# Laying inputs out at launch and loading edge attributes by feature rows

### What is the reference?

```python
h = jnp.maximum(_layernorm(x), 0.0)                       # x: (3125, 128)
# layer 0: edges = edge_attr_16 (50000, 16)
feats = jnp.concatenate([edges, nodes[senders], nodes[receivers]], axis=-1)
h = jax.nn.relu(feats @ msg_w1 + msg_b1)                  # 256 wide
msgs = (h @ msg_w2 + msg_b2) @ msg_w3 + msg_b3
gate = ((relu(msgs @ ag_w1 + ag_b1)) @ ag_w2 + ag_b2) @ ag_w3 + ag_b3
attn = segment_softmax(gate, receivers)
aggr = jax.ops.segment_sum(attn[:, None] * msgs, receivers, n)
u = jnp.concatenate([nodes, aggr], axis=-1)
x = x + (relu(u @ up_w1 + up_b1) @ up_w2 + up_b2) @ up_w3 + up_b3
...
# layer 1: two transformer convolutions (8 heads of 16, then 1 of 128) over the same edges
x = x + conv2(conv1(relu(_layernorm(x))))
```

### What was edited?

The inputs are given to the launch in other layouts: the weights of the first layer packed into two arrays (some already turned), those of the convolutions into one, x and the output by partition, and the attributes also as 16 rows of 50000 edges. The weights and x come in seven loads. The attributes are split by feature rows, in ten blocks, all in the preparation; each part is computed once and stored to its two or three places by one transfer that repeats it. In the edge scoring one load brings 96 rows of 512 consecutive edges for four steps, and the matmul takes each step's 128 columns at an offset read from a new table, attr_at; the turn and the copy are gone, and the skew of TensorE's stages is two pairs shorter. The bias parts are stored by three transfers in the place of twelve, and several stores of the preparation are awaited only at the end of the projection. The output is one store.

```diff
 PARTS = 6
 STACK = PARTS * DE
-STACK_BLOCKS = 8
-STACK_FIRST = 4
+STACK_BLOCKS = 10
 STACK_RING = 3
+GROUPS_OF_EDGES = 8
+GROUP_EDGES = E // GROUPS_OF_EDGES
...
+    def load(self, c, sp, a):
+        sp.dma_start(c.x[:].rearrange("p t d -> p (t d)"), a["x"][:, :]).then_inc(self.s_x, 16)
+        sp.dma_start(self.fold[:], a["fold"][:, :]).then_inc(self.s_fold, 16)
+        for to, of in ((self.rows, "rows"), (self.b_node, "b_node"), (c.w_edge, "w_edge"), (c.first, "first"),
+                       (c.later, "later")):
+            sp.dma_start(to[:], a[of][:, :]).then_inc(self.s_in, 16)
+        self.landed = 16 * 5
...
-            for to, of in w.loads[0::2]:
-                sp.dma_start(to, of).then_inc(w.s_in, 16)
-
-        @block.scalar
-        def _(act):
-            whole = (TILES - 1) * P
-            act.dma_start(c.x[:, 0:TILES - 1, :], a["x"][0:whole, :].rearrange("(t p) d -> p t d", p=P)
-                          ).then_inc(w.s_x, 16)
-            act.wait_ge(w.s_zero, 1)
-            act.dma_start(c.x[0:LAST_ROWS, TILES - 1, :], a["x"][whole:N, :]).then_inc(w.s_x, 16)
-            for to, of in w.loads[1::2]:
-                act.dma_start(to, of).then_inc(w.s_in, 16)
+            w.load(c, sp, a)
...
-                for i in range(4):
-                    sp.dma_start(c.bg_parts[n:n + 1, i, :], bg_part[:, n, :]).then_inc(s_bias, 16)
+                stack.send(sp, c.bg_parts[n:n + 1, :, :], bg_part[:, n:n + 1, :].to_broadcast([1, 4, D]))
...
             sp.wait_ge(s_masked, 1)
-            sp.dma_start(c.mask_dram.rearrange("(r a) m -> r (a m)", a=4),
-                         mask.rearrange("r a m -> r (a m)")).then_inc(s_kept, 16)
+            stack.send(sp, c.mask_dram.rearrange("(r a) m -> r (a m)", a=4), mask[:].rearrange("r a m -> r (a m)"))
             for n in range(2):
-                sp.dma_start(c.reset_dram[n:n + 1, :].rearrange("o (r a) -> (o r) a", a=4),
-                             resets[:, n, :]).then_inc(s_kept, 16)
+                stack.send(sp, c.reset_dram[n:n + 1, :].rearrange("o (r a) -> (o r) a", a=4), resets[:, n, :])
             sp.wait_ge(s_parts, 16 * 9)
-            sp.wait_ge(s_out, 16)
-            sp.wait_ge(s_bias, 16 * 12)
-            sp.wait_ge(s_kept, 48)
...
-            for n in range(STACK_FIRST):
+            for n in range(STACK_BLOCKS):
                 stack.pool_rest(pool, n)
                 stack.pool_low(pool, n)
...
+            for n in range(STACK_BLOCKS):
+                if n + 1 < STACK_BLOCKS:
                     stack.act_high(act, n + 1)
                 stack.act_mid(act, n)
+                stack.act_store(act, n)
                 if n:
-                    stack.act_store(act, n - 1)
-            stack.act_store(act, STACK_FIRST - 1)
+                    stack.act_store_low(act, n - 1)
+            stack.act_store_low(act, STACK_BLOCKS - 1)
...
-            v.tensor_copy(ag3_wide, w.ag3[:].to_broadcast([P, P]))
-            v.tensor_copy(agb2, w.cols[:, 3:4].to_broadcast([P, P])).then_inc(s_flat, 1)
...
+            in_quad = chunk[0:1, :].rearrange("o (q s) -> o q s", s=4)
+            link(v.tensor_tensor(behind_first.rearrange("o (q s) -> o q s", s=4), in_quad,
+                                 in_quad[:, :, 0:1].to_broadcast([1, QUADS, 4]), ALU.subtract))
+            v.tensor_scalar(c.attr_at[:], behind_first, float(P), None, ALU.mult)
...
-            pe.wait_ge(w.s_in, w.landed)
-            for x, ps in ((w.w2, pt[0]), (w.u2, pt[1])):
-                for k in range(2):
-                    for i in range(2):
-                        nc.tensor.transpose(ps[:, (k * 2 + i) * P:(k * 2 + i + 1) * P],
-                                            x[:, i, k * P:(k + 1) * P], c.ident[:])
-            nc.tensor.transpose(pa[:, 0:P], w.ag2[:], c.ident[:]).then_inc(s_turn, 1)
...
-                    if stack is not None:
-                        stack.act_between(act, n - 2)
...
                 q = it * PAIRS + k
-                if messages and k % 2 == 0:
-                    sp_chunk[:] = load_four(nc, SP, c.chunk_at, 2 * q, CHUNKS * P * STACK)
                 if k % 2 == 0:
+                    half = it * (PAIRS // 2) + k // 2
+                    if messages:
+                        chunk = nc.values_load_multi_w_load_instructions(
+                            c.chunk_at[0:1, bass.ds(2 * q, 1)], engines=[SP], min_val=0, max_val=CHUNKS * P,
+                            skip_runtime_bounds_check_because="prepare computes chunks inside their range for any edges")[1][0]
                     need(sp, s_hot, q - PAIRS + 2)
                     if messages:
-                        need(sp, s_aturn, q - PAIRS + 2)
-                    half = it * (PAIRS // 2) + k // 2
+                        need(sp, s_dst, q - PAIRS + 2)
                     sp.dma_start(local[:, k // 2, :], local_rows[bass.ds(half, 1), :].to_broadcast([P, 4 * P])
                                  ).then_inc(s_local[k // 2], 16)
-                if messages:
-                    for j in range(2):
-                        of = c.attr_dram[bass.ds(sp_chunk[k % 2 * 2 + j], P * STACK)]
-                        sp.dma_start(attr[:, k, j, :], of.rearrange("(p d) -> p d", p=P)).then_inc(s_attr[k], 16)
+                    if messages:
+                        of = c.attr_dram[bass.ds(chunk, STACK * E)].rearrange("(r e) -> r e", r=STACK)
+                        sp.dma_start(attr_t[:, k // 2, :], of[:, 0:4 * P]).then_inc(s_attr[k // 2], 16)
...
-            def turn_attr(it, k):
-                q = it * PAIRS + k
-                pe.wait_ge(s_attr[k], 32 * it + 32)
-                need(pe, s_attr_t, q)
-                for j in range(2):
-                    last = nc.tensor.transpose(p_attr[:, j * P:(j + 1) * P], attr[:, k, j, :], c.ident_bf[:])
-                last.then_inc(s_aturn, 1)
+            pe_tile, pe_attr = [], []
 
             def pick(it, k):
                 q, s = it * PAIRS + k, k % 2
                 if k % 2 == 0:
                     pe_tile[:] = load_four(nc, PE, c.tile_at[3 * Q], 2 * q, (TILES - 1) * 3 * Q)
+                    if messages:
+                        pe_attr[:] = load_four(nc, PE, c.attr_at, 2 * q, 3 * P)
+                        pe.wait_ge(s_attr[k // 2], 16 * it + 16)
                 pe.wait_ge(s_hot, q + 1)
                 need(pe, s_sum, q - 1)
-                if messages:
-                    pe.wait_ge(s_attr_t, q + 1)
                 for j in range(2):
                     to = p_dst[s][:, j * Q:(j + 1) * Q]
                     parts = table_flat[:, bass.ds(pe_tile[k % 2 * 2 + j], 3 * Q)]
                     if messages:
-                        nc.tensor.matmul(to, attr_t[:, k, j * P:(j + 1) * P], c.w_stack[:], start=True, stop=False)
+                        edges = attr_t[:, k // 2, bass.ds(pe_attr[k % 2 * 2 + j], P)]
+                        nc.tensor.matmul(to, edges, c.w_stack[:], start=True, stop=False)
...
-                skewed(pe, [(4, gate_hidden), (3, turn_hidden), (2, pick), (0, turn_attr)], 4)
+                skewed(pe, [(2, gate_hidden), (1, turn_hidden), (0, pick)], 2)
...
-                def keep_attr(it, k):
-                    q = it * PAIRS + k
-                    act.wait_ge(s_aturn, q + 1)
-                    need(act, s_dst, q - PAIRS + 1)
-                    nc.scalar.copy(attr_t[:, k, :], p_attr[:, 0:2 * P]).then_inc(s_attr_t, 1)
...
-                skewed(act, [(3, relu_hidden), (3, lambda it, k: store(act, it, k)), (0, keep_attr)], 3)
+                skewed(act, [(0, lambda it, k: store(act, it, k)), (0, relu_hidden)], 0)
...
-                sp.dma_start(out[0:(TILES - 1) * P, :].rearrange("(t p) d -> p t d", p=P),
-                             c.h[:, 0:TILES - 1, :]).then_inc(s_out, 16)
-                sp.dma_start(out[(TILES - 1) * P:N, :], c.h[0:LAST_ROWS, TILES - 1, :]).then_inc(s_out, 16)
-                sp.wait_ge(s_out, 32)
+                sp.dma_start(out[:, :], c.h[:].rearrange("p t d -> p (t d)")).then_inc(s_out, 16)
+                sp.wait_ge(s_out, 16)
...
-        self.rows_in = P - 3
-        self.edges = E // self.rows_in // STACK_BLOCKS
-        rows, edges = self.rows_in, self.edges
-        self.x = st.sb("x", [rows, STACK_BLOCKS, edges, DE])
-        self.rest = st.sb("rest", [rows, 2, edges, DE])
-        self.parts = st.sb("parts", [rows, STACK_RING, edges, STACK], BF16)
-        self.zeros = st.sb("zeros", [P, 2 * STACK], BF16)
+        self.width = GROUP_EDGES // STACK_BLOCKS
+        self.x = st.sb("x", [P, GROUP_EDGES])
+        self.rest = st.sb("rest", [P, 2, self.width])
+        self.hi, self.mid, self.low = (st.sb(n, [P, STACK_RING, self.width], BF16) for n in ("hi", "mid", "low"))
...
+        self.rows = c.attr_dram[0:STACK * E].rearrange("(s p e) -> p s e", s=PARTS, p=P)
...
+    def send(self, sp, to, of):
+        self.sent += 1
+        sp.dma_start(to, of).then_inc(self.s_sent, 16)
...
```

(207 more changed lines are left out.)

73 lines of the change are left out of this document (28 added, 45 removed).

### What does the profiler show before the change?

How to read it: one execution, slowest core, us unless ns; L and a number is a source line. 1 busy time by engine, 2 the same in 40 slices (tenths; PEclk the granted TensorE clock), 3 DMA queues, 4 the chain that set the end, 5 groups by cost and what they waited for, 6 DMA issues and landing times. The chain is left out here.

```text
span 2339.5 us, 54431 instructions
## 1 busy us (share of the span) xinstructions
PE 1748.3 (75%) x11132; PEld 1403.5 (60%) x11133; DVE 1476.8 (63%) x4530; ACT 949.0 (41%) x2663; POOL 1279.0 (55%) x1385
## 2 busy tenths in 40 slices
PE   3269999999995899796667776666664776667773
PEld 1118888888884677583256665555523665555662
DVE  5444555555555999814467777777655677777775
ACT  2243333333333788532244334444332444444332
POOL 2247767677772000010477777777416777777770
PEclk9588999999997999997767567868675556665565
DMA  4249999999994788500455555555214444444441
GB/s 132 105 138 256 269 263 268 266 270 269 270 266 150 222 259 259 161 0 15 136 145 145 143 144 145 147 145 147 69 51 135 135 133 133 132 132 132 133 120 41
DMA packets 271995, 379.07 MB, mean 162 GB/s; under 512 B 101961, under 2 KB 172061, under 8 KB 270757
## 3 DMA queue, kind: packets, MB, share of 16 engines
q0 software_dynamic: 59904, 165.79, 26.6%
q1 hardware_dynamic: 177728, 144.85, 22.6%
q10 hardware_dynamic: 34229, 67.06, 7.8%
HBM read 286.92 MB, written 90.53 MB: 161 GB/s over the span
## 5 line engine op out<-in xcount | busy, mean ns | idle before, releaser
L1237 POOL DMA_INDIRECT edge_got<-gather_dram,edge_index x832 | 804.1, 966 | 259.3 <-issue 224.8
L1300 PE MATMUL edge_sum<-edge_got,edge_sum_hot 128*128 128x136 f32 (+1 forms) x1664 | 437.5, 410 | 238.6 <-DVE edge_got L1419 187.2
L1300 PEld LDWEIGHTS edge_sum<-edge_got,edge_sum_hot 128*128 128x128 f32 x1664 | 348.0, 289 | 281.3 <-issue 266.8
L1001 POOL DMA_INDIRECT score_got<-gather_dram,score_index x416 | 393.6, 946 | 161.2 <-issue 107.8
L1258 PE MATMUL edge_dst<-sums_table,edge_pick_hot 128*128 x2496 | 333.1, 285 | 80.1 <-DVE edge_prod L1361 59.2
L1258 PEld LDWEIGHTS edge_dst<-sums_table,edge_pick_hot 128*128 128x128 bf16 x2496 | 269.6, 130 | 134.2 <-issue 100.7
L1109 DVE TENSOR_TENSOR score_got<-score_dst,score_got 128x512 f32<-128x512 f32 x208 | 144.0, 692 | 264.0 <-PE score_dst L1034 250.9
L1361 DVE TENSOR_TENSOR edge_prod<-edge_dst,edge_got 128x512 f32<-128x512 f32 x208 | 143.6, 690 | 220.7 <-DMA edge_got<-gather_dram,edge_index 200.1
L1331 ACT ACTIVATE edge_away<-keep_node_row,keep_neg_local 128x128 f32<-128x128 f32 x832 | 265.1, 391 | 0.0
L1318 ACT ACTIVATE edge_weight_row<-edge_diff 128x128 f32<-128x128 f32 (+1 forms) x52 | 16.1, 309 | 582.2 <-DVE edge_diff L1408 582.2
L1060 PE MATMUL score_gate<-first_wg,score_hid_t 128*128 128x128 f32 x1664 | 237.0, 286 | 0.7 <-ACT score_hid_t L1082 0.7
(11 more groups left out here) (342 smaller groups left out, 2685.1 us busy)
## 6 DMA issues: line engine op xcount, KB each, us to landing
payload_dram<-score_got ACTq DMA_DIRECT2D x208, 257.0 KB
agg_pay<-payload_dram SPq DMA_DIRECT2D x208, 257.0 KB
edge_pick_hot<-hot_dram SPq DMA_DIRECT2D x208, 128.0 KB
score_local<-local_dram SPq DMA_DIRECT2D x104, 128.0 KB
hot_dram<-score_hot SPq DMA_DIRECT2D x104, 128.0 KB
edge_got<-gather_dram,edge_index POOLq DMA_INDIRECT x832
score_attr<-attr_dram SPq DMA_DIRECT2D x416, 24.0 KB
attr_dram<-stack_parts ACTq DMA_DIRECT2D x8, 1171.9 KB
```

The costliest lines, as they stand in the source:

```text
L1001: nc.gpsimd.indirect_dma_start(got[:, k, j, :], None, c.gather_dram[layer][:, :], bass.IndirectOffsetOnAxis(ap=index[:, k // 2, k % 2 * 2 ...
L1237: nc.gpsimd.indirect_dma_start(got[:, k, j, :], None, c.gather_dram[layer][:, :], bass.IndirectOffsetOnAxis(ap=index[:, k // 2 % 6, at:at ...
L1300: last = nc.tensor.matmul(p_sum[k % 4][:, j * F:(j + 1) * F], sum_hot[:, k // 2 % 4, at * P:(at + 1) * P], got[:, k, j, D:W], start=True, ...
```

### How fast was the old version?

| | |
|---|---|
| median of 3 runs | 2342.71 us |
| lowest, highest | 2340.58, 2349.45 us |
| profiled execution, time | 2341.38 us |
| profiled execution, span | 2339.5 us |
| mean granted TensorE clock | 0.782 |
| PE busy | 1748.3 us (75%) |
| DVE busy | 1476.8 us (63%) |
| POOL busy | 1279.0 us (55%) |
| ACT busy | 949.0 us (41%) |
| HBM read, written | 286.92 MB, 90.53 MB |

### What did the forecast say?

TensorE was taken to pace the edge scoring, with GpSimd's gathers the next limit close by. Gains of 23 (scoring), 7 (loads), 14 (preparation), 20 (projection) and 2 us (output) sum to 66 us, giving 2277 us, range 2258 to 2306.

### What happened to the run time?

Run time went up by 0.52%.

The changed kernel takes 2355.14 us (median of 4 runs, 2353.16 to 2356.93), the kernel before 2341.64 us beside it. The ratio is 1.0052, with a 95% interval of 1.0033 to 1.0071: a little slower, where a gain of 66 us was forecast.

A forecast was written before the change was run, and what follows sets the result against it.

The forecast's parts named there:

- a gain of 66 us: Whole kernel: the sum of five gains, 23 + 7 + 14 + 20 + 2 us, giving 2277 us.
- TensorE's saving in the scoring: Layer 0 edge scoring: two turns off TensorE save 0.16 us a pair; 0.11 us times 208 pairs taken, about 23 us.
- GpSimd's gathers as the next limit: Edge scoring: GpSimd's gather issue and rest limit a pair to 2.50 us; 2.57 us taken with start and drain.
- The way to the other side: Edge scoring: second table and load order make a pair 0.5 us longer, 104 us lost, 2404 us; slower given 0.04.
- the first of the two named: Edge scoring, slower case: TensorE reads a second table of four offsets for every two pairs; no separate size given.
- The other half of that sentence: Edge scoring, slower case: TensorE waits for a load in the same order as its matmuls; no separate size given.
- The loads of the first stage: Kernel start: a few large loads for some forty small ones give back about 7 us of 13.2 us idle.
- The preparation: Preparation: three bias stores for twelve, not awaited there, end it some 14 us earlier, though all ten blocks are split there.
- the forecast's sign: Whole kernel: faster by over 0.5%, given 0.93; within 0.5% had 0.03 and slower by over 0.5% had 0.04.
- The projection: Projection: without splitting between its tiles it needs an estimated 46 us in place of 66, 20 us less.
- The output store: Output: a single store gives about 2 us.

### Why was the prediction wrong?

The main cause: in the edge scoring TensorE has to read a second table of four offsets for every two pairs and to take its attribute columns at computed addresses. With that table left out and the columns fixed, all else as changed, the kernel took 2296.82 us in the place of 2355.14. So this one part costs 58 us, more than the 45 us that everything else in the change gives back.

**TensorE's saving in the scoring: the step that failed.** The forecast took two turns a pair off TensorE, 0.16 us, and had GpSimd's gathers as the next limit, for a gain of 23 us. It counted matmuls and put the second table at nothing: it took the queue that issues them as free. A table read keeps that queue for 0.33 us by the trace. Before, there was one read for two pairs; after, two stand behind each other, and from 300 to 600 us two pairs take 5.69 us in the place of 5.27. The scoring grew from 564 to 603 us: 39 us lost, 62 us off the forecast. The sign was visible ahead: TensorE was busy for 551 of 558 us, so there was hardly any idle time in which more work of its queue could hide. With the read put back, and one computed address of four, the kernel took 2343.96 us; so the read with one address is 47 us of the 58 and the three other computed addresses 11 us. Reading TensorE's table twice in the old kernel, with nothing else changed, cost 25.5 us (2367.93 and 2342.40 us), which shows that the cost needs nothing else of the change. Why a read is worth 0.25 us there and 0.45 us here (47 us over 104 reads) was not tested; the shorter skew and the missing turns of the changed kernel are open as reasons.

**The gain without it.** The forecast took GpSimd's gathers as the next limit, for 23 us. With the table left out, 17 us were gained, between first gather and softmax (563 to 547 us). Gathers came every 1.27 us, where the forecast had read a bare pace of 1.25 us, so GpSimd was near its limit as forecast. But TensorE was still busy for 99.6 of 100 us and the DMA share was 0.99, so it is not shown that GpSimd alone is the next limit.

**The way to the other side was named, with too small a chance.** The forecast said that the second table and the load awaited in TensorE's order could make a pair 0.5 us longer and the time 2404 us, in a case given 0.04. The pairs became 0.21 us longer (5.69 less 5.27, halved), not 0.5, and the mechanism was the first of the two named. It had a price in the trace already: the read of the first table, at least 0.33 us in the same queue, was not looked up. The other half of that sentence, a late load, is ruled out, since the kernel with the same loads and no second table took 2296.82 us and moves 276 GB/s in the place of 246.

**The loads of the first stage: right.** The preparation starts 7.1 us earlier, 7 were forecast.

**The preparation: mis-sized, 14 us forecast, none found.** The forecast was that twelve tiny bias stores in SyncE's queue set the end of this stage. It takes 78.2 us where it took 76.6. The small stores did leave the path: those of the bias are issued in 1.9 us in the place of 17.6, and SyncE is through at 83.8 us. But all ten blocks of attributes are now split here, which the forecast named and put at nothing, and ScalarE waited 35.9 us for a buffer whose store was under way. With five buffers in the place of three the preparation ended 11.5 us earlier and the kernel took 2345.22 us. The forecast looked at the engine that ended the stage before and not at the one that would end it after. Alone this miss would have left the forecast's sign right; the 62 us in the scoring are the larger part.

**The projection: right.** It takes 45.1 us, 46 were forecast, since nothing is split between its tiles; with unchanged code the stage took 47.6 to 48.9 us in three other kernels, so the match within 1 us is partly luck. The output store, from its issue to the end of the kernel, takes 6.0 us in the place of 9.6: 3.6 us gained, where 2 were forecast. Behind the scoring the changed kernel is 3.1 us longer; the same stages, unchanged but for that store, varied from 1599.6 to 1610.4 us over the five other kernels' profiles, so nothing is read into that.

### What carries over to other kernels?

Where an engine is busy for nearly all of a stage, price its instruction queue as well as its work: an offset read from a table and a computed address can be time there, as they were here, and an instruction removed from the engine may have cost less than the read that replaces it. Look up such a read in the trace of before, where one of its kind usually stands already. When work is moved into another stage, ask which engine then ends that stage, and whether its buffers come free in time.

### What did the runs show of the hardware?

A read of four offsets from SBUF into registers took 0.33 us in TensorE's queue, and each one added to the scoring cost 0.25 us (old kernel) or 0.45 us (changed kernel, one computed address included) of elapsed time. From 300 to 600 us, at a granted clock of 1.00, TensorE was busy for 99.9% of the time without the added read, and for 98% (old kernel) and 95% (changed kernel) with it. No other engine's queue was tested for that.

While the attributes are loaded and stored with 125 partitions, in the preparation of before, the DMA share is 0.31 at 121 GB/s, and never above 0.34 in any 5 us of it; with 128 partitions and five buffers it is 0.64 at 215 GB/s. These windows are from the kernel before, and then from the changed kernel with five buffers:

```profile
40.00:85.00 45.00, 19.85 (x80) 11.95 (x80) 42.28 (x81) 17.38 (x23) 14.51 (x8) 0.71 0.31 121
```

```profile
40.00:88.00 48.00, 15.80 (x76) 10.21 (x74) 43.18 (x73) 14.30 (x21) 32.28 (x20) 0.62 0.64 215
```

The Trainium skill, in the page "DMA: Bandwidth & Descriptors", section "Why a DMA increments its semaphore by 16 and not by 1", says that a transfer is spread over the largest number of engines, at most 16, that divides the slowest dimension (other than 1) of both its sides; for 125 partitions that would be 5 of 16. The trace agrees with its 0.31, and in its records of single packets exactly five are under way at once for 68% of the 45 us. No run changed the number of partitions alone: the sizes of the rows changed with it, so the cause is argued and not shown.
